# Products up and the expansion of the routing weights as tiles of 64 by 64

### Which function is being tuned?

```python
def _moe(tokens, router_w, w1, b1, w2, b2):
    N = tokens.shape[0]
    E = router_w.shape[0]
    logits = tokens.astype(jnp.float32) @ router_w.astype(jnp.float32).T
    probs = jax.nn.softmax(logits, axis=-1)
    rw, re = jax.lax.top_k(probs, TOP_K)
    if TOP_K > 1:
        rw = rw / jnp.maximum(rw.sum(-1, keepdims=True), 1e-12)
    rw = rw.astype(tokens.dtype)
    combine = jnp.zeros((N, E), tokens.dtype).at[jnp.arange(N)[:, None], re].set(rw)
    out = tokens
    for e in range(E):
        h = jax.nn.gelu(tokens @ w1[e] + b1[e], approximate=False)
        y = h @ w2[e] + b2[e]
        out = out + combine[:, e:e + 1] * y
    return out
...
h = _layernorm(h + _L0_attn_ref(h), axis=-1)
h = _layernorm(h + _L0_ffn_ref(h, ...), axis=-1)
```

### What was edited?

Each product of `up` and of `expand` with 64 rows by 128 columns of weights becomes two with 64 by 64, one for each half of the output's partitions. Both halves read the same moving operand. The four matmuls of a unit go to the four quarters of the array, first the two that write partitions 0 to 63 of their banks, then the two that write 64 to 127. Types, banks, waits and the number of multiplications are the same.

```diff
@@ up
-                for r in range(2):
-                    rows = slice(64 * r, 64 * r + 64)
-                    last = mm(bank(r), w1s[rows, 128 * i:128 * i + 128], hT[rows, BLK * y:BLK * y + BLK],
-                              start=True, stop=True)
+                for m in (0, 64):
+                    for r in range(2):
+                        rows = slice(64 * r, 64 * r + 64)
+                        last = mm(bank(r)[m:m + 64, :], w1s[rows, 128 * i + m:128 * i + m + 64], hT[rows, BLK * y:BLK * y + BLK],
+                                  start=True, stop=True)
                 last.then_inc(s_up, 1)
@@ expand
-                for r in range(2):
-                    rows = slice(64 * r, 64 * r + 64)
-                    last = mm(bank(2 + r), sel[rows, 128 * i:128 * i + 128], combT[rows, y % 2, :], start=True, stop=True)
+                for m in (0, 64):
+                    for r in range(2):
+                        rows = slice(64 * r, 64 * r + 64)
+                        last = mm(bank(2 + r)[m:m + 64, :], sel[rows, 128 * i + m:128 * i + m + 64], combT[rows, y % 2, :],
+                                  start=True, stop=True)
                 last.then_inc(s_ex, 1)
```

### What does the profiler show before the change?

One profiled execution on the slowest core, in us unless ns is written; L12 is line 12 of the kernel. 1 busy time (PEld: TensorE's weight loads), 2 busy tenths in 40 slices (PEclk: granted clock), 3 DMA queues, 4 the chain that ended last, 5 costly groups with the idle time before them and its releaser, 6 DMA issues.

```text
span 865.2 us, 31141 instructions
## 1 busy us (share of the span) xinstructions
PE 849.4 (98%) x13496; PEld 441.7 (51%) x13496; DVE 776.6 (90%) x916; ACT 658.9 (76%) x1309; POOL 185.4 (21%) x191
## 2 busy tenths in 40 slices
PE   8999999999999999999999999999999999999995
PEld 6544456755555555555555555555555555543331
DVE  3688999998999899989998999899989999989994
ACT  0178887887888788878887888788878878978874
POOL 1084910000400000000000000000000299948323
PEclk9999999999999999999999999999999999999998
DMA  9983140000000000000000000000000000000111
GB/s 287 338 209 75 27 87 4 3 3 2 3 2 3 2 3 3 2 3 3 2 3 3 2 3 3 3 2 2 4 2 3 4 2 3 3 1 2 37 26 37
DMA packets 31576, 26.06 MB, mean 30 GB/s; under 512 B 12552, under 2 KB 29456, under 8 KB 31440
## 3 DMA queue, kind: packets, MB, share of 16 engines
q1 hardware_dynamic: 22912, 15.54, 7.4%
q10 hardware_dynamic: 8464, 8.52, 3.3%
q0 software_dynamic: 64, 0.01, 0.0%
HBM read 17.77 MB, written 2.10 MB: 23 GB/s over the span
## 4 chain that ended last, share of the span: by engine, by line
PE 93%; DVE 3%; ACT 2%; issue 1%; DMA 0%; POOLq 0%; DVEq 0%; POOL 0%; ACTq 0%
PE ps L564 38%; PE ps L581 26%; PE ps L594 13%; PE ps L665 3%; PE ps L748 3%; PE ps L607 2%; PE ps L473 1%; PE ps L487 1%; ACT ring L965 1%; DVE ring L1259 1%; PE ps L677 1%; PE ps L477 1%; DVE sums L1051 1%; PE ps L461 0%; ACT ring L928 0%
## 5 line engine op out<-in xcount | busy, mean ns | idle before, releaser
L1094 DVE TENSOR_TENSOR ring<-ring 128x1024 f16<-128x1024 f32 x512 | 604.8, 1232 | 41.2 <-ACT ring L965 40.1
L965 ACT ACTIVATE ring<-ps 128x1024 f32<-128x1024 f32 x512 | 519.6, 1021 | 128.7 <-PE ps L564 128.4
L564 PE MATMUL ps<-big 64*64 64x512 f16 x6144 | 376.3, 376 | 1.3 <-ACT ring L965 0.9
L581 PE MATMUL ps<-ring,both_f 64*64 64x512 bf16 x4096 | 275.2, 384 | 0.0
L564 PEld LDWEIGHTS ps<-big 64*64 64x64 f16 x6144 | 176.0, 106 | 159.3 <-ACT ring L965 5.5
L581 PEld LDWEIGHTS ps<-ring,both_f 64*64 64x64 f16 x4096 | 119.2, 106 | 106.7
L594 PE MATMUL ps<-ring,both_f 64*64 64x512 f16 x2048 | 154.3, 376 | 0.1
L965 ACT ACTIVATION_READ_ACCUMULATOR ring<-ps 128x1 f32 x512 | 101.3, 198 | 0.0
L392 POOL TENSOR_SCALAR stat<-stat 128x16 f32<-128x16 f32 (+2 forms) x4 | 2.9, 722 | 449.7 <-DVE stat L1143 449.4
L594 PEld LDWEIGHTS ps<-ring,both_f 64*64 64x64 f16 x2048 | 59.7, 107 | 51.9 <-issue 1.9
L928 ACT ACTIVATE ring<-ps,b1s 128x512 f32<-128x512 f32 x64 | 40.4, 682 | 17.5 <-PE ps L665 17.4
(11 more groups left out here) (192 smaller groups left out, 559.8 us busy)
## 6 DMA issues: line engine op xcount, KB each, us to landing
ring<-in_x_dram ACTq DMA_DIRECT2D x6, 1024.0 KB, 13.4
ring<-in_x_dram SPq DMA_DIRECT2D x6, 1024.0 KB, 20.2
big<-big SPq DMA_DIRECT2D x16, 128.0 KB, 2.4
out_dram<-h SPq DMA_DIRECT2D x14, 128.0 KB, 2.4
both_f<-in_x_dram ACTq DMA_DIRECT2D x1, 1024.0 KB, 22.6
both_f<-in_x_dram SPq DMA_DIRECT2D x1, 1024.0 KB, 23.8
big<-in_x_dram SPq DMA_DIRECT2D x1, 1024.0 KB, 25.9
big<-in_x_dram ACTq DMA_DIRECT2D x1, 1024.0 KB, 12.5
```

The source lines that it names most:

```text
L564: last = mm(bank(SLOT_BANK[slot_of(s)] + r)[m:m + 64, :], of_k[r][:, 128 * k + m:128 * k + m + 64], of_q[r][:, q0 + 512 * r:q0 + 512 * r + ...
L581: last = mm(bank(sums_bank(s // NT) + half)[m:m + 64, :], fs[64 * r:64 * r + 64, s % NT, m:m + 64], probs[64 * r:64 * r + 64, s % 8, :].bi ...
L965: a(probs[:, s % 8, :], bank(SLOT_BANK[slot_of(s)], 2), ACT.Exp, accum_out=rowsum[:, s:s + 1]).then_inc(s_pr, 1)
L1094: tt(probs_lo[:, s % 8, :], probs[:, s % 8, :], probs[:, s % 8, :].bitcast(BF16)[:, 1:2 * QC:2], ALU.subtract).then_inc(s_lo, 1)
```

### What were the times without the change?

| | before |
|---|---|
| median of 3 runs | 867.92 us (866.68 to 869.82) |
| the profiled execution, its own time | 867.23 us |
| span of its profile | 865.2 us |
| TensorE's granted clock, share of full speed | 0.996 |
| TensorE matmul busy | 849.4 us, 98% of the span |
| TensorE weight loads busy | 441.7 us, 51% |
| VectorE busy | 776.6 us, 90% |
| ScalarE busy | 658.9 us, 76% |

### Did it help?

Run time stayed within half a per cent, down by 0.27%.

| | before | after |
|---|---|---|
| median time | 868.26 us (866.17 to 870.07, 19 runs) | 865.94 us (865.15 to 866.99, 19 runs) |
| ratio | | 0.9973, 95% interval 0.9966 to 0.998 |
| the profiled execution, its own time | 867.23 us | 866.93 us |
| span of its profile | 865.2 us | 864.9 us |

The change makes the kernel faster by 0.27%, 2.3 us between the medians. The two profiled executions differ by 0.3 us only, so one trace of each can't hold the whole difference; which part each stage has is read stage by stage.

A forecast was written before the change was run, and what follows sets the result against it. TensorE was taken to set the end in the tail. Expansion +0.3, shape changes +0.75 and shorter loads -0.75 us summed to about +0.3 us, giving 868.2 us, with a range of 865.3 to 872.5 us.

The forecast's parts named there:

- A change within 0.3%: Whole kernel: time within 0.3% of before, chance 0.60, against 0.14 for faster and 0.26 for slower by over 0.3%.
- Four quarters of the array run at once, in 32 bits too: Products up in every unit: four narrow 32-bit matmuls were expected to run at once and cost the same as two wide.
- the feared 0.85 us more a unit: Products up: if four 32-bit tiles do not run at once, up to 0.85 us more in each of 32 units, up to 895 us.
- The expansion costs up to 0.01 us more a unit: Expansion in all 32 units: four 16-bit tiles at 0.225 us against 0.22 us for two wide, at most 0.3 us in all.
- A change of tile shape costs 0.15 us ahead of the products up: Start of the products up: 1.06 us behind another tile shape, 0.91 us behind the same; the difference is the price.
- Five units behind the token transposes lose 0.75 us by it: Products up behind token transposes, whose shape would now differ: 5 x 0.15 = 0.75 us more.
- Most of what shorter loads give is eaten by there being twice as many: Products up, 27 units: loads of 135 instead of 185 ns could save 1.35 us, mostly eaten; the sum credited 0.75 us.
- All 32 units were priced as units of the tail: All units: products up at 1.06 us and expansion at 0.22 us, about 34 and 7 us of the run.
- The time was taken to move with TensorE's chain alone: Tail: the chain of waits stays on TensorE, which sets the end, so every nanosecond of the two changed pieces counts.

### Why the prediction missed the direction

The prediction was 868.2 us, 0.3 us more than before; measured were 865.94 us, 2.3 us less, with a ratio of 0.9973 (0.9966 to 0.998). A change within 0.3% was called the likeliest and came, but the sign was wrong. The two terms that made most of the gain that has been traced, 0.55 and 0.8 us, were not in the prediction's sum; that the time still lies in its range is luck.

The gain has no single cause. In the means it is 2.4 us, in three parts, which the span of each run (first to last instruction) and its time beyond the span (the time less the span) separate.

- About 0.9 us are in the span: 863.87 us in the mean after, 864.80 in 70 further runs of the kernel before, a difference with a standard error of 0.16. The pieces of the trace show 0.68 us of it, and the main cause there is the shape of the neighbours: 0.55 us come from the few changed pieces that stand among the attention's tiles of 64 by 64, whose shape they now share. The runs of before with a known span are later ones than those of after; its mean was 864.86 us in 47 of them on one chip and 864.67 in 23 on another, so some 0.2 us of the 0.9 may be such a shift.
- About 0.8 us lie beyond the span, 2.83 us in the mean before and 2.06 after. They do not come from the tiles.
- The rest, 0.7 us, stays open: the 19 runs of before that were timed beside the change have a mean of 868.32 us, the 70 further ones 867.63, and the spans of the 19 were not recorded.

Point by point:

- *Four quarters of the array run at once, in 32 bits too.* Right. Behind tiles of the same shape the four 32-bit products of a unit take 0.86 us, less than the 0.91 us of two wide ones (64 by 128) behind their own shape; the feared 0.85 us more a unit did not come.
- *The expansion costs up to 0.01 us more a unit.* The sum charged this bound whole, 0.3 us. It stayed at 0.22 us in most units, and took 0.27 in those behind the transposes of the routing weights.
- *A change of tile shape costs 0.15 us ahead of the products up.* Right in size: narrow ones (64 by 64) take 1.02 us behind another shape and 0.86 behind their own, 0.16 us less. With only the products up made narrow, the wide 16-bit expansion behind them took 0.32 us instead of 0.22; with only the expansion narrow it took 0.34. The Trainium skill, "TensorEngine Tiling (Array Packing)", Key Properties, says that a change of tiling mode, not of the tile alone, drains TensorE. The traces agree that such a change costs time, 0.10 to 0.16 us here.
- *Five units behind the token transposes lose 0.75 us by it.* Right in kind, 0.55 us in size: those products up went from 0.91 to 1.02 us, five times.
- *Most of what shorter loads give is eaten by there being twice as many.* The sum did not follow these words: of 1.35 us it kept 0.75, over half. The load fell from 185 to 131 ns, and the products up behind most other pieces from 1.06 to 1.02 us, so 0.04 of the assumed 0.05 us a unit stayed; that the shorter loads give it is argued from their length, no run had them alone. Over the blocks with token transposes this and the losses above cancel (63.69 us before, 63.71 after), and the last units, which have none, gain 0.14 us. The sum had 0.3 us more for the whole.
- *All 32 units were priced as units of the tail.* This step failed. The first unit's products up and expansion and the second unit's products up are issued while the attention still runs, between its tiles of 64 by 64. The price of a change of shape that the prediction charged in five places was there to be saved, ahead of the narrow pieces and ahead of the attention's tiles behind them: 0.56 to 0.43 us and 0.56 to 0.48 for the attention's sums, 0.32 to 0.22 for the expansion, and 1.06 to 0.86 for the second unit's products up, of which some 0.04 are what narrow products up gain in the tail too. From the start of the first products up to the end of the logits behind the second this stretch fell from 6.62 to 6.07 us. With narrow tiles there alone it took 6.07 us again; with narrow tiles everywhere else it kept 6.62.
- *The time was taken to move with TensorE's chain alone.* This step failed too. The kernel before spends 2.0 to 4.7 us beyond its span, the changed one 2.02 to 2.13. With the wide tiles kept and ten idle matmuls behind TensorE's last work, that part was 2.02 to 2.10 us in all twelve runs, at a span of 864.75 us in the mean. So this part of the gain hangs on the program's instructions, not on the shape of the tiles. What takes that time in the kernel before, and why twenty instructions more end it, no trace here shows.

That both halves of the change belong together is shown by each alone: products up alone in narrow tiles made the span 1.07 us longer, the expansion alone 1.55 us, both together 0.9 us shorter. With one of them wide, the two change the shape between them in every unit.

### What carries over to other kernels?

Price a change of tile shape by what stands next to the piece in TensorE's order, unit by unit: here a piece in its neighbours' shape was 0.1 to 0.2 us shorter, and pieces that follow each other had to change together. A difference of a few tenths of a per cent between two programs is split first into the span and what lies beyond it; where the latter moves, an edit that does no useful work, such as ten idle matmuls here, shows whether it belongs to the change.

### What did the runs show of the hardware that was not expected?

- A change of shape also costs the piece behind: the attention's 16-bit sums took 0.56 us behind wide tiles, and 0.43 or 0.48 us behind narrow ones, though they were not edited.
- The time beyond the span was 2.0 to 4.7 us for one program and 2.0 to 2.2 us in every run of six others (the full change, narrow tiles in the attention alone, in the tail alone, each half alone, and idle matmuls). Two traces of the one program, with 2.03 and 3.14 us beyond the span, both have a span of 865.2 us, and 94.34 and 94.36 us from the first products up to the last products down.
- The first 17 us, up to the first token product, differed by up to 1.5 us between traces, while from the first products up to the last products down three traces with wide tiles agreed within 0.03 us.
